# Graph layer and attention layer on eight cores: VectorE's small operations reordered, constants made early, r of the last block in another PSUM bank

### Which function is being tuned?

```python
def gnn0(states, adj):                       # W_msg, W_ih, W_hh, biases: weights
    agg = adj @ states                       # 4096x4096 @ 4096x128
    msg = relu(agg @ W_msg.T + b_msg)
    r = sigmoid(i_r + h_r); z = sigmoid(i_z + h_z)
    n = tanh(i_n + r * h_n)                  # i_*: of msg, h_*: of states
    return (1.0 - z) * n + z * states

def gnn1(x, adj, beta):
    norm2 = norm(x, axis=1, keepdims=True)
    cos = beta * (x @ x.T) / (norm2 @ norm2.T + 1e-7)
    P = softmax(cos + (1.0 - adj) * -1e9, axis=1)
    return P @ x

h = maximum(layernorm(x), 0.0);  x = x + gnn0(h, adj)
h = maximum(layernorm(x), 0.0);  x = x + gnn1(h, adj, beta)
```

### Which lines change?

- The seven operations of `constants()` and the first running maximum `own_max(1)` stand between the first and the second layer norm of x, instead of behind all of them; an activation of one column per partition stands first in ScalarE's program.
- r of the last block is accumulated in the free bank of sums, not in GC.
- The gates, layer norm and inverse square roots of a block are cut into steps with semaphores and slots of their own; the slots of most steps are changed.
- ScalarE writes the scaled values in float32 (`h1`) and then their high part for the whole block; VectorE takes the low part in one operation per block instead of one per tile.
- Which loads are used whole changes in the second group (five loads to four); SUM is 8, WEIGH 14.

```diff
-WHOLE_LOADS = ((5,), (0, 1, 3, 5, 7), (3, 5), (3, 5), (3, 5), (3, 5), (3, 5), (3, 5, 6))
+WHOLE_LOADS = ((4, 5, 6), (0, 3, 5, 6), (3, 5), (3, 5), (3, 5), (3, 5), (3, 5), (3, 5, 6))
 STEP = {
-    "sums taken": 0, "h turned": -12, "msg product": 0, "hT": -1, "msgT": 1, "r, z and hn products": 2,
-    "r, z and hn": 4, "in product": 4, "reset part": 5, "kept part": 7, "candidate's argument": 6, "candidate": 8,
-    "gate": 8, "gru turned": 9, "residual": 9, "norms": 14, "invert": 12, "invert again": 14, "normalise": 14,
-    "values high": 21, "keys turned": 15, "keys high": 18, "keys low": 20, "values low": 27, "norms kept": 16,
-    "h parts": -1, "centred": 13,
+    "sums taken": 0, "h turned": -11, "msg product": 0, "hT": -6, "msgT": 1, "r, z and hn products": 2,
+    "r, z and hn": 4, "in product": 4, "reset part": 7, "kept part": 8, "candidate's argument": 7, "candidate": 10,
+    "gate": 8, "gru turned": 9, "residual": 9, "norms": 16, "values high": 26, "keys turned": 15, "keys high": 20,
+    "keys low": 21, "values low": 33, "norms kept": 17, "h parts": -1, "centred": 14, "candidate's part": 8,
+    "statistics": 9, "aggregated": 9, "means": 9, "inverse": 15, "inverse's end": 15, "lengths": 16, "values": 26,
 }
...
 LAST_STEP = {
-    "sums taken": 5, "h turned": -3, "msg product": 7, "hT": 9, "msgT": 14, "r, z and hn products": 11,
-    "r, z and hn": 16, "in product": 16, "reset part": 14, "kept part": 15, "candidate's argument": 19,
-    "candidate": 23, "gate": 21, "gru turned": 27, "residual": 22, "norms": 25, "invert": 33, "invert again": 35,
-    "normalise": 35, "values high": 40, "keys turned": 41, "keys high": 39, "keys low": 42, "values low": 49,
-    "norms kept": 42, "h parts": 9, "centred": 25,
+    "sums taken": 4, "h turned": -4, "msg product": 5, "hT": 1, "msgT": 11, "r, z and hn products": 11,
+    "r, z and hn": 13, "in product": 20, "reset part": 15, "kept part": 14, "candidate's argument": 16,
+    "candidate": 20, "gate": 19, "gru turned": 28, "residual": 20, "norms": 27, "values high": 40, "keys turned": 42,
+    "keys high": 33, "keys low": 41, "values low": 48, "norms kept": 41, "h parts": 4, "centred": 26,
+    "candidate's part": 19, "statistics": 20, "aggregated": 20, "means": 20, "inverse": 29, "inverse's end": 30,
+    "lengths": 36, "values": 40,
 }
-ADD, EXP, SUM, LOW, WEIGH = 1, 6, 6, 6, 13
+INVERSE = 12
+ADD, EXP, SUM, LOW, WEIGH = 1, 6, 8, 6, 14
...
+def inverse_slot(b, k):
+    first, last = step_of(b)["inverse"], step_of(b)["inverse's end"]
+    return END[b] + first + (last - first) * k // (INVERSE - 1)
...
+    def r_bank(b):
+        return (GC if b < NB - 1 else AGG[NB % 2])[:, 0:width(b)]
...
     def _(act):
+        act.wait_ge(s_id, 2)
+        nc.scalar.activation(first_use[:, :], ones[:, :], ACT.Relu)
...
         def values_high(o):
-            act.wait_ge(s_hs, o + 1)
-            for r in range(BLOCKS[o]):
-                last = nc.scalar.activation(vals_hi[:, TILE0[o] + r, :], z1[:, r, :], ACT.Copy, scale=h_scale[:, r:r + 1])
-            last.then_inc(s_vh, 1)
+            act.wait_ge(s_h1, o + 1)
+            nc.scalar.activation(vals_hi[:, nodes(o), :], h1[:, 0:BLOCKS[o], :], ACT.Copy).then_inc(s_vh, 1)
...
         def values_low(g):
             dve.wait_ge(s_vh, g + 1)
-            for r in range(BLOCKS[g]):
-                last = nc.vector.scalar_tensor_tensor(out=vals_lo[:, TILE0[g] + r, :], in0=z1[:, r, :],
-                                                      scalar=h_scale[:, r:r + 1], in1=vals_hi[:, TILE0[g] + r, :],
-                                                      op0=ALU.mult, op1=ALU.subtract)
-            last.then_inc(s_vl, 1)
+            nc.vector.tensor_tensor(vals_lo[:, nodes(g), :], h1[:, 0:BLOCKS[g], :], vals_hi[:, nodes(g), :],
+                                    ALU.subtract).then_inc(s_vl, 1)
...
         layer_norm0(0)
+        constants()
+        own_max(1)
         layer_norm0(1)
         layer_norm0(2)
-        for n in range(1, NPC):
+        for n in range(2, NPC):
             own_max(n)
...
-            if s == NT:
-                constants()
...
+            for g in range(NB):
+                for k in range(INVERSE):
+                    if s == inverse_slot(g, k):
+                        inverse(g, k)
...
         def h_parts(g):
             h = hT[:, g % 2, 0:width(g)]
             pe.wait_ge(s_hT, g + 1)
-            if g:
-                pe.wait_ge(s_kl, g)
-            else:
-                pe.wait_ge(s_w, 16)
-            product(GC[:, 0:width(g)], 4, h, stop=False)
+            if g == 0:
+                pe.wait_ge(s_w, 16)
+            elif g < NB - 1:
+                pe.wait_ge(s_kl, g)
+            else:
+                pe.wait_ge(s_aggT, g)
+            product(r_bank(g), 4, h, stop=False)
             product(GA[:, 0:width(g)], 5, h, stop=False)
```

More of the change, by code:

```diff
@@ L45 @@
+    "r, z and hn": 4, "in product": 4, "reset part": 7, "kept part": 8, "candidate's argument": 7, "candidate": 10,
+    "gate": 8, "gru turned": 9, "residual": 9, "norms": 16, "values high": 26, "keys turned": 15, "keys high": 20,
+    "keys low": 21, "values low": 33, "norms kept": 17, "h parts": -1, "centred": 14, "candidate's part": 8,
+    "statistics": 9, "aggregated": 9, "means": 9, "inverse": 15, "inverse's end": 15, "lengths": 16, "values": 26,
 }
 QUERY_STEP = {
-    "h1 normalised": 20, "queries turned": 23, "queries high": 23, "queries low": 25,
+    "h1 normalised": 22, "queries turned": 23, "queries high": 25, "queries low": 25,
@@ L48 @@
 }
 PRE_STEP = {
[L50 to L54, removed]
+    "sums taken": 3, "h turned": -4, "msg product": 1, "hT": 3, "msgT": 7, "r, z and hn products": 6,
@@ L55 @@
+    "r, z and hn": 13, "in product": 8, "reset part": 9, "kept part": 9, "candidate's argument": 9, "candidate": 16,
+    "gate": 11, "gru turned": 11, "residual": 13, "norms": 19, "values high": 39, "keys turned": 15, "keys high": 23,
+    "keys low": 20, "values low": 39, "norms kept": 29, "h parts": 6, "centred": 17, "candidate's part": 10,
+    "statistics": 13, "aggregated": 13, "means": 14, "inverse": 19, "inverse's end": 22, "lengths": 26, "values": 33,
 }
 LAST_STEP = {
-    "sums taken": 5, "h turned": -3, "msg product": 7, "hT": 9, "msgT": 14, "r, z and hn products": 11,
@@ L157, in build_program @@
     ones16 = sb("ones16", [P, 1], f16)
+    first_use = sb("first_use_of_scalar_engine", [P, 1])
     stats = sb("stats", [P, NT, 6])
@@ L181, in build_program @@
     mean_neg = sb("mean_neg", [P, R])
+    h1 = sb("h1", [P, R, D])
     n2 = sb("n2", [P, R])
@@ L204, in build_program @@
     OUT = ps[:, 7, :]
-    DEN = AGG[NB % 2]
+    DEN = AGG[(NB - 1) % 2]
     s_x = [sem(f"x_loaded{m}") for m in range(len(GROUPS))]
@@ L238, in build_program @@
     s_nps = sem("in_product")
+    s_reset = sem("reset_part_ready")
     s_t = sem("n_argument_ready")
+    s_kept = sem("kept_part_ready")
+    s_gate = sem("candidate_part_ready")
     s_n = sem("n_ready")
@@ L243, in build_program @@
     s_x1 = sem("x1_ready")
+    s_stats = sem("stats_ready")
+    s_aggr = sem("means_and_variances_ready")
     s_mean = sem("means_ready")
     s_z1 = sem("z1_ready")
+    s_va = sem("variances_ready")
     s_n2 = sem("norms_squared_ready")
+    s_inv = sem("step_of_inverse_roots_done")
+    s_norm = sem("lengths_ready")
+    s_kept_norms = sem("inverse_norms_ready")
     s_hs = sem("h1_scale_ready")
@@ L250, in build_program @@
     s_vl = sem("vals_lo_ready")
-    s_n2taken = sem("norms_squared_taken")
+    s_h1 = sem("h1_ready")
     s_qps = sem("queries_turned")
@@ L446, in take_h @@
             if g >= 2:
-                act.wait_ge(s_g, g - 1)
+                act.wait_ge(s_kept, g - 1)
             nc.scalar.activation(hT[:, g % 2, 0:width(g)], GA[:, 0:width(g)], ACT.Copy, scale=1.0 / (H_SCALE * A_SCALE)).then_inc(s_hT, 1)
@@ L459, in gates @@
             if g:
+                act.wait_ge(s_kept, g)
                 act.wait_ge(s_g, g)
-            nc.scalar.activation(rT[:, 0:w], GC[:, 0:w], ACT.Tanh, bias=b_half[:, 0:1], scale=0.5).then_inc(s_r, 1)
+            nc.scalar.activation(rT[:, 0:w], r_bank(g), ACT.Tanh, bias=b_half[:, 0:1], scale=0.5).then_inc(s_r, 1)
             act.wait_ge(s_zps, g + 1)
@@ L473, in centred @@
             if o:
-                act.wait_ge(s_vl, o)
+                act.wait_ge(s_h1, o)
                 act.wait_ge(s_kps, o)
@@ L482, in norms @@
             if o:
-                act.wait_ge(s_n2taken, o)
+                act.wait_ge(s_inv, (INVERSE - 1) * (o - 1) + 1)
             for r in range(BLOCKS[o]):
@@ L500, in normalise, with values @@
             last.then_inc(s_h1n, 1)
+        def values(o):
+            act.wait_ge(s_hs, o + 1)
+            if o:
+                act.wait_ge(s_vl, o)
+            for r in range(BLOCKS[o]):
+                last = nc.scalar.activation(h1[:, r, :], z1[:, r, :], ACT.Copy, scale=h_scale[:, r:r + 1])
+            last.then_inc(s_h1, 1)
         def values_high(o):
```

(105 more changed lines are left out.)

### What does the profiler show before the change?

How to read it: one execution, slowest core, us unless ns; L and a number is a source line. 1 busy time by engine, 2 the same in 40 slices (tenths; PEclk the granted TensorE clock), 3 DMA queues, 4 the chain that set the end, 5 groups by cost and what they waited for, 6 DMA issues and landing times.

```text
span 349.0 us, 5894 instructions; the slowest of 8 cores (346.0 to 349.0 us)
## 1 busy us (share of the span) xinstructions
PE 310.9 (89%) x1503; PEld 168.4 (48%) x1503; DVE 287.0 (82%) x633; ACT 202.7 (58%) x381; POOL 1.2 (0%) x9
## 2 busy tenths in 40 slices
PE   0759995999999999999999999999999999978563
PEld 0224442455445544554455444544455588765433
DVE  3388897579887998799888998899889987978753
ACT  0335803458557955785578556956696657355431
POOL 1000000000000000000000000000000000000000
PEclk9969998999999999999999999999999999998565
DMA  5999796469791899189937995699668970300001
GB/s 140 281 332 360 209 309 229 172 234 299 280 339 57 318 315 340 73 307 289 340 136 269 303 314 200 241 282 330 233 223 274 314 278 3 120 2 2 2 0 37
DMA packets 11125, 76.65 MB, mean 220 GB/s; under 512 B 1488, under 2 KB 1488, under 8 KB 2000
## 3 DMA queue, kind: packets, MB, share of 16 engines
q1 hardware_dynamic: 10800, 76.22, 65.3%
q10 hardware_dynamic: 288, 0.00, 0.0%
HBM read 75.96 MB, written 0.26 MB: 218 GB/s over the span
## 4 chain that ended last, share of the span: by engine, by line
DVE 50%; PE 19%; issue 17%; ACT 5%; DMA 4%; DVEq 3%; SPq 0%; ACTq 0%
DVE split_lo L616 10%; PE ps L933 6%; DVE p L635 5%; DVE mask_ring L759 4%; PE ps L943 4%; DVE p L772 4%; DMA xs<-x_nodes 4%; DVE p_lo L787 3%; DVE p_sum L781 3%; DVE xs L748 2%; PE ps L936 2%; PE ps L938 2%; PE ps L937 2%; ACT split_hi L434 2%; DVE stats L592 2%
## 5 line engine op out<-in xcount | busy, mean ns | idle before, releaser
L616 DVE SCALAR_TENSOR_TENSOR split_lo<-adj_ring,split_hi 128x1024 f16<-128x1024 f32 x76 | 90.8, 1217 | 4.5 <-ACT split_hi L434 2.5
L933 PE MATMUL ps<-adj_ring,h 128*128 128x512 f32 (+1 forms) x216 | 87.9, 545 | 0.0
L434 ACT ACTIVATE split_hi<-adj_ring 128x1024 f16<-128x1024 f32 x76 | 76.3, 1042 | 0.0
L936 PE MATMUL ps<-split_hi,h_hi 128*128 128x512 f16 (+1 forms) x172 | 60.9, 354 | 0.4 <-DVE split_lo L616 0.4
L937 PE MATMUL ps<-split_lo,h_hi 128*128 128x512 f16 (+1 forms) x172 | 60.9, 354 | 0.0
L938 PE MATMUL ps<-split_hi,h_lo 128*128 128x512 f16 (+1 forms) x172 | 60.9, 354 | 0.0
L933 PEld LDWEIGHTS ps<-adj_ring,h 128*128 128x128 f32 x216 | 40.1, 190 | 32.7 <-issue 29.7
L512 ACT ACTIVATE p_hi<-p,p_bias 128x512 f16<-128x512 f32 x32 | 22.9, 716 | 29.2 <-DVE p L772 29.2
L943 PE MATMUL ps<-msgT,wT 128*128 128x512 f32 (+1 forms) x54 | 26.5, 574 | 4.3 <-ACT msgT L454 3.6
L772 DVE SCALAR_TENSOR_TENSOR p<-ps,keys_part_of_logits,mask_ring 128x512 f32<-128x512 f32 x32 | 23.9, 747 | 6.2 <-PE ps L1014 4.0
L1027 PE MATMUL ps<-xs,p_hi 128*128 128x128 f16 x128 | 25.5, 232 | 3.0 <-DVE p_lo L787 3.0
(11 more groups left out here) (109 smaller groups left out, 410.3 us busy)
## 6 DMA issues: line engine op xcount, KB each, us to landing
adj_ring<-adj_t SPq DMA_DIRECT2D x62, 1024.0 KB, 9.0
mask_ring<-adj_t SPq DMA_DIRECT2D x8, 1024.0 KB, 6.8
xs<-x_nodes SPq DMA_DIRECT2D x1, 1280.0 KB, 17.6
xs<-x_nodes SPq DMA_DIRECT2D x1, 512.0 KB, 12.8
wT<-weights_t SPq DMA_DIRECT2D x1, 448.0 KB, 25.3
xs<-x_nodes SPq DMA_DIRECT2D x1, 256.0 KB, 3.1
out_nodes<-x_rest SPq DMA_DIRECT2D x1, 256.0 KB, 2.4
bias<-biases ACTq DMA_DIRECT2D x1, 3.5 KB, 3.3
```

Of the source, the lines that this page charges most:

```text
L434: nc.scalar.activation(split_hi[:, split_buffer(n), :], piece(n), ACT.Copy, scale=A_SCALE).then_inc(s_hi, 1)
L616: nc.vector.scalar_tensor_tensor(out=split_lo[:, split_buffer(n), :], in0=piece(n), scalar=A_SCALE, in1=split_hi[:, split_buffer(n), :], o ...
L933: last = nc.tensor.matmul(sums, lhsT=h0[:, j, :], rhs=piece(n)[:, part], start=j == 0, stop=j == NT - 1)
L936: nc.tensor.matmul(sums, lhsT=h0_hi[:, j, :], rhs=hi, start=j == 0, stop=False)
```

### How fast was the old version?

| | before |
|---|---|
| time, median of 3 (lowest to highest) | 353.02 us (352.93 to 353.08) |
| profiled execution: its time / span of its slowest core | 351.41 us / 349.0 us |
| spans of the eight cores | 346.0 to 349.0 us |
| TensorE busy | 310.9 us (89%), 1503 instructions |
| VectorE busy | 287.0 us (82%), 633 instructions |
| ScalarE busy | 202.7 us (58%), 381 instructions |
| chain that ended last | VectorE 50%, TensorE 19%, issue 17%, ScalarE 5% |

### What was predicted before the run?

TensorE was taken to set the pace from the second x transfer to the last adjacency sum, so gains must come from its waits: 1 + 3.5 + 0.8 + 4 = 9.3, taken as 9, giving 344.0 us, range 340.5 to 349.0.

### Faster or slower?

The kernel now needs 3.1% less time.

| | before | after |
|---|---|---|
| time, median of 4 (lowest to highest) | 353.04 us (352.93 to 353.08) | 342.11 us (341.92 to 342.35) |
| ratio, 95% interval | | 0.9691 (0.9674 to 0.9708) |
| profiled execution: time / span | 351.41 / 349.0 us | 342.35 / 340.7 us |

The kernel is 10.9 us faster, within the range. Run again on another chip, the changed kernel took 341.46 us against 353.54, ratio 0.9669 (0.9642 to 0.9695). The two profiled spans differ by 8.3 us only: the profiled execution of the kernel before was 1.6 us shorter than its median, that of the changed kernel 0.2 us longer, and what lies outside the span was 0.8 us longer before.

The account below looks back on a forecast made before the run.

Parts of the forecast that it names:

- Constants: Product after the first message: seven linked operations made before the second layer norm end TensorE's 3.61 us wait, minus 3.5 us.
- One load fewer used whole: In block 1, one load fewer is used whole; four units save 0.21 us each, 0.8 us in all.
- The middle: Five middle blocks: reworking VectorE's small operations returns at most TensorE's 0.6 us idle per block; counted as 1 us.
- The tail: Last block: r in a free bank saves 2.7 us and more, earlier gates some of 3.0; counted as 4 us.
- the 2.2 us wait before the last logits: Tail: this wait of TensorE stays, because the last block's chain of inverse roots keeps its length.
- The values in one operation: Middle blocks: one VectorE operation for the low values instead of four mostly makes VectorE idler; inside the middle's 1 us.
- the early table load: Kernel start: loading the table early gains nothing, since TensorE waits for the second x group anyway.
- The strongest way to slower: Middle blocks: twelve inverse steps in one slot delay a split piece, 2.5 us in each of five: 356.5 us; slower 0.07.

### Why the prediction came out inside its range, with its largest term wrong and two too small

Forecast were 344.0 us; measured were 342.11 against 353.04. The main cause is the place of seven tiny operations: with the constants made early alone the kernel before took 346.93 instead of 352.46 us, 5.5 us less, and with them alone put back the changed kernel took 348.59 instead of 342.11, 6.5 us more. Progress is told below from one block's message to the next: the message of a block is the product that stands in TensorE's program directly behind the block's sums.

**Constants, forecast 3.5 us, measured 5.5.** The mechanism was right: TensorE waited 3.61 us for the first message, whose activation waited for constants that VectorE reached late. The term was too small because it took the wait alone. In the kernel before, the granted clock is 0.58 in the 4 us behind the wait (58 to 62 us), and the three pairs of products there take 4.35 us up to the next one (57.92 to 62.27), where the changed kernel needs 2.58 (54.56 to 57.14): 1.8 us more, lost while TensorE counts as fully busy. Wait and slow products make 5.4 us. The prediction priced the half speed in the tail and not here. By the Trainium skill ("TensorE: Matmul & The Clock Gate", "Why this matters for your kernels") idle gaps between bursts of matmuls are to be avoided since the clock drops back to half; this trace agrees, with 3.61 us idle, then 0.58.

**One load fewer used whole, forecast 0.8 us, about 0.6 seen.** Between the messages of blocks 0 and 1 the changed kernel needs 33.45 us, the kernel with only the constants moved 34.04. That is the size of the term, but other steps changed in the stretch too, and it was not tried alone.

**The middle, forecast 1 us, 2.4 measured.** From block 1's message to block 6's the kernel takes 177.3 us instead of 179.7. The prediction took TensorE's visible idle time, 0.64 us in 36 or some 3 us in five blocks, as the limit, and a third of it as the gain. The limit held, but the gain was mostly not in that idle time. Over the four blocks behind block 2 (144.34 us before, 142.57 after) TensorE has 700 records in both at full clock, yet its busy time fell from 142.0 to 140.8 us and its idle time only from 2.3 to 1.8. The likely reading is that small waits hide in records whose ends are modelled. The gain is not from the constants alone (179.68 us with them alone) nor from the values' one operation (177.37 us without it). By elimination the new slots and the looser links remain; which of them it is stays open, as neither was tried alone.

**The tail, forecast 4 us, 0.2 measured.** This is the step that failed. Its first half came true: from the end of the last sums to the last block's turned GRU output it took 15.9 us (301.08 to 316.93) instead of 19.8 (308.64 to 328.42), 3.9 less. With r alone put back in the shared bank TensorE waits 2.46 us again and the kernel takes 343.56 us, so the bank is worth 1.5 to 2.4 us.

But the prediction added this up to the end, and it did not get there. It said that the 2.2 us wait before the last logits stays because the chain of inverse roots keeps its length. The chain did keep it: it ended 7.6 us behind the turned output before (336.0 us) and 7.7 us behind it after (324.6 us). But it no longer set the time of the last keys' low part, which the last logits need. That now waited for the turning of the keys, which stood in TensorE's order behind 4.6 us of weighing at half clock and came at 325.6 us. In the kernel before the same order cost nothing, since the weighing ended (333.75 us) before the chain did. The weighing itself had hardly moved: it starts 20.5 us behind the last sums before and 19.9 us after, because it waits 3.4 us for the low part of block 7's values, which VectorE now makes behind the last block's residual and statistics instead of ahead of them. So part of the early gain was work put off.

From turned output to last logits 8.2 us became 10.6. From those logits to the end it was 13.2 us instead of 12.4, with the clock at 0.50 throughout now and at 0.73 in 336 to 340 us before. And up to the last sums the tail had lost 0.6 us. With the turning of the last keys alone moved ahead of the weighing (slot 42 to 28) the kernel took 339.66 us, 2.4 us less: this is where most of the tail's gain had gone.

**The values in one operation, "mostly makes VectorE idler".** True for the middle, wrong for the tail. With the values' parts made in the old way the kernel took 344.69 against 341.46 us, and the traces have the difference between the messages of blocks 6 and 8 (44.1 against 41.0 us), none in the middle. The cause is mainly a buffer: without h1, z1 is free only when VectorE's low part is done, and the next block's z comes 1.9 us after the means that it needs, TensorE waiting 2.0 us for z.

**The early one-column activation, which the prediction calls the early table load, forecast nothing.** The traces agree: TensorE's first products start at 11.09 us, where they wait for the first adjacency load, instead of at 11.16, and the next ones, behind the second x group, at 22.04 us instead of 21.69.

The strongest way to slower, twelve linked steps in one slot holding up a split piece in each middle block, did not appear: TensorE has no wait for a split piece in the changed kernel.

That the total was only 1.9 us off is thus luck in part: a tail overrated by 3.8 us stands against constants and middle underrated by 3.4, and another 2.6 us between the medians do not show in the spans of the two profiled executions.

### What carries over to other kernels?

Where one engine is full and another "82% busy", look for the single long wait of the full one and follow it back to what that wait needs, however small: here one semaphore behind seven operations of some 0.15 us was worth 5.5 of 10.9 us. Price a wait of TensorE with the clock behind it. And when one input of a join comes earlier, ask which other input arrives last from now on, and what was put off to make room: in an in-order engine an order that was free before can hold most of the gain.

### What did the runs show of the hardware?

- After a pause of TensorE of 3.61 us the six float32 records behind it took 4.35 us to the next one instead of 2.58; after one of 5.05 us the same pairs stood 1.84 and 1.71 us apart instead of 0.86. The granted clock was 0.51 in 57.9 to 61.4 us and 1.00 in 61.4 to 62.4 us in the first case; in the second it was 0.50 in 58.4 to 63.6 us. After a pause of 2.46 us, in the kernel with r back in the shared bank, it was 0.54 in 304.3 to 308.0 us.
- In the changed kernel TensorE is busy for 12.6 us of 316 to 340 us, and the granted clock stays at 0.50 to the end. The kernel before falls to 0.50 at about 325.1 us but comes back: 1.00 in 336.0 to 337.5 us, before it falls again. So its last logits but one take 0.38 us for a record of 512 columns, where the changed kernel's take 0.59 and 0.63 us.
- Small operations of VectorE (0.15 to 0.18 us) that wait for the one before start 0.25 to 0.29 us apart, whatever their width from 1 to 20 columns; a full-size operation between them hides this, but in these middle blocks hiding it was worth at most 2.4 us in 177, which is all that the middle gained.
